# Listing full tiles by level, loading early results at a count, and the last norm on ScalarE and VectorE

## The chip, the cores and the metric

The kernel runs on one core of a Trainium2 chip. The metric is the device time of one execution in microseconds. Five engines work side by side, each through its own list of instructions in order: TensorE (PE: matmuls and transposes), VectorE (DVE), ScalarE (ACT), GpSimd (POOL) and SyncE (SP, which here only starts DMA transfers). They wait for one another by semaphores. ACT and POOL start DMA transfers too.

## The reference

Eight batches of 512 tokens with 128 channels pass through one layer. First comes an attention part (causal convolutions of three projections, normalised queries and keys, a triangular inverse in chunks of 64 tokens, a scan over chunks, a norm and an output projection); its result is added to the input and normalised. Then comes a mixture of experts, whose part of the reference, shortened, is:

```python
logits = x @ gate_w.T;  scores = sigmoid(logits)         # 4096 tokens, E = 64 experts
rw = _route(...)      # 4 of 8 groups of experts, then the 8 best experts of each token, weights normalised
expert_out = vmap(lambda g, u, d: silu(x @ g.T) * (x @ u.T) @ d.T)(Wg, Wu, Wd)   # 128 -> 88 -> 128
routed = einsum('eth,te->th', expert_out, rw)
out = layernorm(x + routed + shared_expert(x))           # mean and variance over the 128 channels, eps 1e-5
```

The gate's weights and its bias are drawn at eight times their first scale, so how many tokens an expert receives differs much from expert to expert. There are 4096 x 8 = 32768 pairs of a token and an expert.

## The kernel before

**Attention stage.** `walk_shared` runs the operations of all batches in the order of hand-set due times (`AT`, `CYCLE`), the same list on each engine. For each batch the router ranks its tokens in each expert; POOL then scatters the rows of that batch (`scatter`, L449 to L459), 32 indirect DMAs a batch, into `rows_dram`, where each expert has a region of its own with its rows in the order of the tokens. `carry` holds, per expert, where the next row goes; after the last batch it gives the number of rows of each expert.

**Listing.** When all counts are known, PE, DVE and a few constant matrices work out which rows each tile holds (L973 to L1076 on DVE, L1322 to L1363 on PE). A tile is a set of 128 rows in one of three forms: full (128 rows of one expert, 192 tiles), halved (two runs of 64 rows, 64 tiles) and quartered (four runs of 32 rows, 16 tiles); 272 tiles in all. Before the change the full tiles come in two groups: the first FORE = 160 are taken from the rows of batches 0 to 6, expert after expert, and the other 32 from what is left. Each group is counted by small matmuls (`counted`) and laid out by a pair of larger ones (`placed`: one into bank `pb` for the rows, one into `br` for the expert), with tables `below` and `wide` that DVE makes. `rows_of` turns the two banks into row and column numbers. The semaphore `row_done` lets SP load tiles, `wcol_done` 1 lets ACT copy weights, and PE goes on to the experts after `wcol_done` 2 and `id_done` 2 (L1361, L1362), when everything is listed.

**Experts.** Four tiles of one form make a quad; there are 68. `ORDER` (L58) gives their order: 12 full quads, then four times the same 14 (L55 to L57), in which nine full quads are mixed with four halved and one quartered. `STEPS` puts 10 steps of the shared expert for batches 3 to 7 among the first quads. In step n, PE turns the rows of quad n (L1413), multiplies quad n-2 by gate and up weights (L1399), and quad n-4 by down weights (L1378). SP loads the rows (L411) into a ring of four, ACT copies gate and up weights of each run (L651) and applies silu (L640), DVE works out the weights and places of the rows (L1104 to L1113), multiplies gate by up (L1124) and weights the result (L1089) into `y_sb`, a ring of four quads. POOL scatters it with four indirect DMAs a quad (L482), 128 rows of 512 bytes each, into `y_dram`, where each token has eight places. DVE may fill a ring slot again when the scatters from it have landed (L1088, semaphores `ys`).

**Last norm.** SP waits until all scatters have landed (L418), then loads the results of two times 128 tokens at a time, 1 MB a pair, 16 pairs, in a ring of eight (L424). DVE adds the eight places to four (L1135), PE sums these and the row itself in PSUM (L1424, L1428), DVE takes mean and variance (L672, L676) and adds eps (L1142), POOL raises to the power -0.5 (L442), DVE makes the shift (L680), ACT normalises (L663), SP stores (L431). On SP the store of pair u and the load of pair u + 8 follow one another.

Of the kernel before, what the change touches and what calls it, by code (L numbers as in the profile page):

```python
# [7 lines left out]
U32 = mybir.dt.uint32  # L8
# [6 lines left out]
P = 128  # L15
# [38 lines left out]
LEAD = 12  # L54
MIXED = [{"f": LEAD + 9 * m, "h": FULL_QUADS + 4 * m, "q": FULL_QUADS + HALF_QUADS + m}[kind] + k  # L55
         for m in range(4) for kind, k in (("h", 0), ("f", 0), ("f", 1), ("h", 1), ("f", 2), ("f", 3), ("q", 0), ("f", 4),
                                           ("f", 5), ("h", 2), ("f", 6), ("f", 7), ("h", 3), ("f", 8))]  # L57
# [26 lines left out]
K_ALL = K_SINK + 4 * YRING  # L84
# [33 lines left out]
LAST = len(STEPS)  # L118
STEP_QUADS = range(QUADS)
# [5 lines left out]
def block_program(nc, x_tok, x_chan, Wq, Wk, Wv, Wb, conv_q, conv_k, conv_v, g_rms, Wo, gate_wT, gate_bias,  # L125
                  experts, shared_guT, shared_downT, consts, masks, places, out):
    with ExitStack() as ctx:
# [36 lines left out]
        def by_tile(ap):  # L164
# [26 lines left out]
        xq = [part(4 * RW).rearrange("p (i c) -> p i c", c=RW) for _ in range(RING)]  # L191
        y_sb = [by_tile(part(512)) for _ in range(YRING)]
# [3 lines left out]
        below_e, below_f = part(FORE), part(FULL - FORE)  # L196
# [3 lines left out]
        n_col, n_fore, fore_in, full_in, all_in, full_rest, rest, half_in, quart = (part(2)[:, 0:1] for _ in range(9))  # L200
        fore_min, fore_before, full_min, full_before, half_min, half_before = (part(2)[:, 0:1] for _ in range(6))
        neg_fore, neg_rest, neg_full, neg_half, neg_both = (part(2)[:, 0:1] for _ in range(5))
        coef_e, coef_f, coef_h, coef_q, cum_e, cum_f = (part(2)[:, 0:1] for _ in range(6))
        cum_h, cum_q = [part(2)[:, 0:1] for _ in range(2)], [part(2)[:, 0:1] for _ in range(4)]
        wide_e, wide_f, wide_h, wide_q = (part(P) for _ in range(4))
# [3 lines left out]
        PAIRS, YIN, ROUT = B * NT // 2, 8, 6  # L209
        y4 = [part(2 * PLACES * D).rearrange("p (i j c) -> p i j c", i=2, j=PLACES) for _ in range(YIN)]  # L210
        y_half = [part(2 * 4 * D).rearrange("p (i j c) -> p i j c", i=2, j=4) for _ in range(2)]
        r2 = [part(2 * D).rearrange("p (i c) -> p i c", i=2) for _ in range(ROUT)]
        assert taken[0] <= ARENA, taken[0]
# [35 lines left out]
            ont_mm ont_done res_mm wo_mm st_done mv_done std_done rs_done ve_done rstd_done nmr_done x1_done x1t_mm x1t_done  # L249
# [4 lines left out]
            col_mm col_done ntl_done cum_mm cut_done rest_mm pad_done wide_done e_mm  # L254
# [91 lines left out]
        def _(sp):  # L346
# [70 lines left out]
            for n in range(4):  # L417
                sp.wait_ge(ys[n], 16 * 4 * (QUADS // YRING))  # L418

# [19 lines left out]
        def _(pool):  # L439
            def inverse_std(u):  # L440
                pool.wait_ge(S.ve_done, u + 1)
                pool.tensor_tensor(rstd[u % 2][:, 0:2], var_eps[u % 2][:, 0:2], minus_half[:, 0:2],  # L442
                                   ALU.pow).then_inc(S.rstd_done, 1)

# [39 lines left out]
            for u in range(PAIRS):  # L484
                if u >= 2:
                    pool.wait_ge(S.ln2_done, u - 1)
                inverse_std(u)

        @block.scalar
        def _(act):  # L490
# [167 lines left out]
            for u in range(PAIRS):  # L658
                act.wait_ge(S.nmr_done, B + u + 1)
                if u >= ROUT:  # L660
                    act.wait_ge(out_done[u % ROUT], 16 * (u // ROUT))
# [836 lines left out]
```

## Time and profile before

| | us |
|---|---|
| median of three runs | 836.98 (836.74 to 837.67) |
| span of the profiled execution, first to last instruction | 835.2 |
| PE busy | 690.9 (83%) |
| DVE busy | 451.4 (54%) |
| ACT busy | 365.3 (44%) |
| POOL busy | 530.1 (63%) |
| bytes moved by DMA | 98.49 MB |

The profiled execution's own time is taken as its span and the 1.78 us by which the median of the runs is longer. Each time in a row counts from the start of the span. Busy time of an engine leaves out the issue of instructions and waits. Idle time in front of an instruction is put down to what released it; "issue" means that nothing that the profile shows was waited for.

### The profile page before, as it was taken

The numbers are of one execution on the slowest core, as the hardware profiler recorded it, in microseconds if no ns is written. First come the engines' busy times: TensorE is split into PE (matmuls) and PEld (weight loads), VectorE is DVE, ScalarE is ACT, GpSimd is POOL, SyncE is SP. The second block draws the span as 40 slices with busy tenths as digits, with TensorE's granted clock in tenths as the row PEclk, the third lists the DMA queues.
The fourth block names the chain that finished last, engine by engine and source line by source line (L and its number), as shares of the span: only waits on it lengthen the run. The fifth ranks groups of instructions, "written<-read, shape, count | busy, mean of one in ns | idle before, by whom it ended". The sixth has DMA issues, their size and how long they took to land.

```text
span 835.2 us, 16706 instructions
## 1 busy us (share of the span) xinstructions
PE 690.9 (83%) x5000; PEld 600.3 (72%) x5000; DVE 451.4 (54%) x1487; ACT 365.3 (44%) x917; POOL 530.1 (63%) x552
## 2 busy tenths in 40 slices
PE   5689898989898987766899989979988987970495
PEld 3567676777677766543778989979988987970485
DVE  2246868676867676646665644534443433430384
ACT  1445454636454544241234664654644554430032
POOL 0000277777777777777777777777777777777231
PEclk9899999989998989967599999999997999895598
DMA  8202041414141413112544444444443444311795
GB/s 208 80 1 93 12 153 61 153 60 153 61 153 60 141 61 114 61 60 77 149 123 124 112 121 124 127 122 122 126 119 110 124 110 127 92 53 53 299 407 211
DMA packets 89946, 98.49 MB, mean 118 GB/s; under 512 B 21675, under 2 KB 73603, under 8 KB 89859
## 3 DMA queue, kind: packets, MB, share of 16 engines
q1 hardware_dynamic: 67043, 58.45, 24.5%
q0 software_dynamic: 20992, 37.78, 13.2%
q10 hardware_dynamic: 1824, 1.20, 0.5%
q8 instruction: 42, 0.69, 0.4%
q14 instruction: 45, 0.37, 0.1%
HBM read 55.03 MB, written 42.34 MB: 117 GB/s over the span
## 4 chain that ended last, share of the span: by engine, by line
PE 52%; DVE 11%; issue 8%; POOL 8%; DMA 8%; ACT 6%; SPq 5%; ACTq 0%; POOLq 0%; DVEq 0%
POOL y_dram L482 8%; PE pb L1179 5%; PE pa L1179 5%; PE fc L1154 4%; PE ba L1378 4%; DMA arena<-y_dram 4%; PE fc L1399 3%; PE fb L1399 3%; PE fb L1154 3%; DMA y_dram<-arena 3%; PE fa L1159 3%; PE bb L1378 3%; SPq L411 3%; PE ba L1159 2%; PE pa L1399 2%
## 5 line engine op out<-in xcount | busy, mean ns | idle before, releaser
L458 POOL DMA_INDIRECT rows_dram<-rows x256 | 253.6, 990 | 176.4 <-issue 173.8
L482 POOL DMA_INDIRECT y_dram<-arena x272 | 261.3, 961 | 83.5 <-issue 73.1
L651 ACT ACTIVATE arena<-weights 128x176 f32 x384 | 99.1, 337 | 11.0 <-DVE arena L1035 10.3
L640 ACT ACTIVATE arena<-fb 88x512 f32<-88x512 f32 x39 | 23.1, 593 | 100.9 <-PE fc L1399 90.8
L1179 PE MATMUL pa<-tap,xc 128*128 128x384 f32 (+1 forms) x128 | 54.6, 557 | 9.3 <-DVE tap L948 9.3
L1154 PEld LDWEIGHTS fc<-arena 128*128 128x128 f32 x384 | 48.6, 193 | 16.0 <-ACT arena L547 10.5
L1089 DVE TENSOR_TENSOR arena<-ba,arena 128x512 f32<-128x512 f32 x34 | 23.5, 691 | 67.0 <-DMA y_dram<-arena 52.6
L1154 PE MATMUL fc<-arena 128*128 128x128 f32 x384 | 52.1, 279 | 8.1 <-ACT arena L547 7.3
L1159 PE MATMUL fa<-const,arena 128*128 128x128 f32 x296 | 47.3, 284 | 9.5 <-DMA arena<-rows_dram 4.2
L1378 PE MATMUL bb<-weights,arena 88*128 x336 | 47.8, 293 | 7.3 <-DVE arena L1124 6.0
L1378 PE MATMUL ba<-weights,arena 88*128 x304 | 41.6, 286 | 14.7 <-DVE arena L1124 13.4
L729 DVE COPY_PREDICATED arena<-mask,fc 128x512 f32<-128x512 uint32 x40 | 29.2, 730 | 43.8 <-PE fc L1154 43.8
L1154 PE MATMUL fb<-arena 128*128 128x128 f32 x384 | 51.7, 278 | 0.8 <-DVE arena L729 0.8
L1154 PEld LDWEIGHTS fb<-arena 128*128 128x128 f32 x384 | 48.6, 195 | 4.7 <-DVE arena L729 1.2
L1159 PEld LDWEIGHTS fa<-const,arena 128*128 128x128 f32 x296 | 35.4, 147 | 22.7 <-issue 15.9
L543 ACT ACTIVATE arena<-fa 128x512 f32<-128x512 f32 x40 | 23.8, 596 | 63.4 <-PE fa L1159 63.4
L1378 PEld LDWEIGHTS bb<-weights,arena 88*128 88x128 f32 x336 | 44.0, 207 | 8.7 <-issue 8.7
L1378 PEld LDWEIGHTS ba<-weights,arena 88*128 88x128 f32 x304 | 38.0, 199 | 16.8 <-issue 16.8
L1399 PE MATMUL fc<-arena 128*88 128x128 f32 (+2 forms) x432 | 49.9, 270 | 0.0
L1399 PE MATMUL fb<-arena 128*88 128x128 f32 (+2 forms) x432 | 49.7, 270 | 0.0
L1089 DVE TENSOR_TENSOR arena<-bb,arena 128x512 f32<-128x512 f32 x34 | 23.5, 691 | 48.5 <-DMA y_dram<-arena 41.7
L640 ACT ACTIVATE arena<-pa 88x512 f32<-88x512 f32 x39 | 23.1, 593 | 55.9 <-PE pb L1399 46.7
(293 smaller groups left out, 1469.7 us busy)
## 6 DMA issues: line engine op xcount, KB each, us to landing
arena<-y_dram SPq DMA_DIRECT2D x16, 1024.0 KB, 11.9
arena<-rows_dram SPq DMA_DIRECT2D x192, 76.0 KB
weights<-experts SPq DMA_DIRECT2D x16, 608.0 KB, 6.5
arena<-rows_dram SPq DMA_DIRECT2D x128, 38.0 KB
y_dram<-arena POOLq DMA_INDIRECT x272
rows_dram<-rows POOLq DMA_INDIRECT x256, 2.3
xc<-x_chan SPq DMA_DIRECT2D x8, 256.0 KB, 3.8
x_res<-x_tok SPq DMA_DIRECT2D x8, 256.0 KB, 2.8
```

The source lines that it names most:

```text
L411: sp.dma_start(xq[q % RING][h * n:(h + 1) * n, i, :], rows_dram[bass.ds(at[h][i], n), :]).then_inc(xq_in[q % RING], 16)
L458: pool.indirect_dma_start(rows_dram, bass.IndirectOffsetOnAxis(ap=slot_of(a)[:, i, k:k + 1], axis=0), rows[:, NT * a + i, :], None).then_i ...
L482: pool.indirect_dma_start(y_dram, bass.IndirectOffsetOnAxis(ap=go_to[:, t:t + 1], axis=0), y_sb[q % YRING][:, i, :], None).then_inc(ys[q % ...
L640: act.activation(sil_t[m % 2][0:I, :], gate_of(m)[0:I, :], ACT.Silu).then_inc(S.sil_done, 1)
L651: ins = act.activation(w_here[n % 2][:, (parts(q) * i + h) * 2 * I:(parts(q) * i + h + 1) * 2 * I], weights[:, bass.ds(at[i], 2 * I)], ACT ...
L729: dve.copy_predicated(by_tile(inv), mask_of(k, 0), by_tile(fc[:, :])).then_inc(S.inv_done, 1)
L1089: dve.tensor_tensor(y_sb[q % YRING], by_tile(down_of(m)[:, :]), w_at[q % W_RING][:, :, 0].unsqueeze(2).broadcast_to([P, 4, D]), ALU.mult). ...
L1154: mm = pe.matmul(blk(ps, i), lhs(i), rhs(i), start=True, stop=True)
L1159: mm = pe.transpose(blk(ps, i), src(i), ident)
L1179: mm = pe.matmul(ps[:, 0:m], xc[n][:, at:at + P], tap[:, k, 0:m], start=(k == KS - 1), stop=(k == 0))
L1378: mm = pe.matmul(blk(down_of(m), i), blk(hid_of(q)[h], i)[0:I, :], weights[0:I, bass.ds(at[h][i] + 2 * I, D)], start=(h == 0), stop=(h == ...
L1399: mm = pe.matmul(to[:, c * cols:(c + 1) * cols], weights_of(q, c // parts(q), c % parts(q), k), xt_of(m)[:, c * cols:(c + 1) * cols], star ...
```

## The change

- **Full tiles level by level.** The two groups of full tiles become one of 192, in six levels: first the first full tile of each expert that has one, then the second of each, up to the fourth, then the rest from batches 0 to 6, then the rest of all. Each level has its own table and its own pair of matmuls, which add up in the two banks.
- **The end of the order.** The last 14 quads are no longer mixed: nine full ones, then halved, quartered, and three halved.
- **The early count.** `early_row` keeps the counts after batch 4. `late` is, per expert, its rows of batches 0 to 4 minus the rows in its full tiles; `over` is 1 where that is above 0. PE sums `over` over the experts, and `go_at`, per `ys` semaphore, is the count of the quads up to the last full one plus, where the sum isn't 0, the count of all others.
- **Loads of the results.** SP reads `go_at` into registers and waits for it, then loads pairs 0 and 1 into a part of the arena that is free by then, after PE's last matmul pairs 2 to 9 into the place of the weights, and after all scatters the others. From the ninth load on it waits for the half-sum that frees the ring slot, no longer for the norm.
- **The last norm.** ACT takes the square root (with eps as bias), DVE the reciprocal; POOL has no part in it. ACT issues the stores, each after the norm of the next pair.

The core of the diff (constants, allocations and the parts that only renumber semaphores are left out):

```diff
+MIX_END = [("f", k) for k in range(9)] + [("h", 0), ("q", 0), ("h", 1), ("h", 2), ("h", 3)]
+         for m in range(4) for kind, k in (MIX if m < 3 else MIX_END)]
+EARLY_BATCHES = 5
+FULL_DONE = max(q for q in range(QUADS) if ORDER[q] < FULL_QUADS) + 1
+WAYS = 6
...
 # SP
-            for n in range(4):
-                sp.wait_ge(ys[n], 16 * 4 * (QUADS // YRING))
...
-            for u in range(YIN):
-                load_result(u)
-            for u in range(PAIRS):
-                sp.wait_ge(S.ln2_done, u + 1)
-                sp.dma_start(out[u // 2, u % 2 * 2 * P:(u % 2 + 1) * 2 * P, :].rearrange("(i p) c -> p i c", p=P),
-                             r2[u % ROUT]).then_inc(out_done[u % ROUT], 16)
-                if u + YIN < PAIRS:
-                    load_result(u + YIN)
+            sp.wait_ge(S.go_at_done, 2)
+            at = [sp.value_load(go_at[0:1, n:n + 1], min_val=16 * 4 * (FULL_DONE // YRING), max_val=16 * 4 * (QUADS // YRING))
+                  for n in range(YRING)]
+            for n in range(YRING):
+                sp.wait_ge(ys[n], at[n])
+            sp.wait_ge(S.gu_mm, LAST_SHARED + 1)
+            for u in range(YFREE):
+                load_result(u)
+            sp.wait_ge(S.ye_mm, LAST)
+            for u in range(YFREE, YEARLY):
+                load_result(u)
+            for n in range(YRING):
+                sp.wait_ge(ys[n], 16 * 4 * (QUADS // YRING))
+            for u in range(YEARLY, PAIRS):
+                load_result(u)
...
 # POOL
-            for u in range(PAIRS):
-                if u >= 2:
-                    pool.wait_ge(S.ln2_done, u - 1)
-                inverse_std(u)
...
 # ACT
+            def store(u):
+                act.wait_ge(S.ln2_done, u + 1)
+                act.dma_start(out[u // 2, u % 2 * 2 * P:(u % 2 + 1) * 2 * P, :].rearrange("(i p) c -> p i c", p=P),
+                              r2[u % ROUT]).then_inc(out_done[u % ROUT], 16)
+            for n in range(PAIRS + 2):
+                if n < PAIRS:
+                    u = n
+                    act.wait_ge(S.mv_done, B + u + 1)
+                    if u >= 2:
+                        act.wait_ge(S.rs_done, B + u - 1)
+                    act.activation(std[u % 2][:, 0:2], mean_var[u % 2][:, 0:2, 1], ACT.Sqrt, bias=ln_eps[:, 0:1]).then_inc(S.std_done, 1)
+                if 0 <= n - 1 < PAIRS:
...
+                if 0 <= n - 2 < PAIRS:
+                    store(n - 2)
...
 # DVE, listing
+            dve.tensor_scalar(n_early[0:E], pa[0:E, 32:33], base, None, ALU.subtract)
...
+            dve.tensor_scalar(way_from[0:E, 0:WAYS - 1], unit[0:E, 0:WAYS - 1], way_from[0:E, WAYS - 1:WAYS], None,
+                              ALU.min).then_inc(S.ntl_done, 1)
+            dve.wait_ge(S.ntl_done, 4)
+            dve.tensor_tensor(way_size[0:E], way_from[0:E, 1:WAYS + 1], way_from[0:E, 0:WAYS], ALU.subtract)
+            dve.tensor_scalar(way_from_p[0:E], way_from[0:E, 0:WAYS], float(P), None, ALU.mult)
+            dve.tensor_scalar(way_neg[0:E], way_from[0:E, 0:WAYS], -1.0, None, ALU.mult).then_inc(S.ntl_done, 1)
+            dve.wait_ge(S.rest_mm, 1)
+            dve.tensor_copy(way_cum[0:E + 1], pa[0:E + 1, 40:40 + WAYS]).then_inc(S.cut_done, 1)
...
+            for k in range(WAYS):
+                dve.tensor_scalar(below_w[k][0:E + 1, :], unit[0:E + 1, full], way_cum[0:E + 1, k:k + 1], None, ALU.is_ge)
+                dve.tensor_scalar(wide_w[k][0:E + 1, :], share[0:E + 1, :], way_coef[0:E + 1, k:k + 1], float(P), ALU.mult,
+                                  ALU.mult).then_inc(S.wide_done, 1)
...
+            dve.scalar_tensor_tensor(out=late[0:E], in0=neg_full[0:E], scalar=float(PART), in1=n_early[0:E], op0=ALU.mult,
+                                     op1=ALU.add).then_inc(S.cut_done, 1)
...
+            dve.tensor_scalar(over[0:E], late[0:E], 0.0, None, ALU.is_gt)
...
+            dve.wait_ge(S.over_mm, 1)
+            dve.tensor_scalar(late[0:1], ba[0:1, 0:1], float(P), 1.0, ALU.mult, ALU.min).then_inc(S.go_at_done, 1)
+            dve.wait_ge(S.go_at_done, 1)
+            dve.scalar_tensor_tensor(out=go_at[0:1, :], in0=const[0:1, K_MORE:K_MORE + YRING], scalar=late[0:1, 0:1],
+                                     in1=const[0:1, K_FULL:K_FULL + YRING], op0=ALU.mult, op1=ALU.add).then_inc(S.go_at_done, 1)
...
 # DVE, last norm
-                    dve.tensor_scalar(var_eps[u % 2][:, 0:2], mean_var[u % 2][:, 0:2, 1], LN_EPS, None, ALU.add).then_inc(S.ve_done, 1)
...
+                    dve.reciprocal(rstd[u % 2][:, 0:2], std[u % 2][:, 0:2]).then_inc(S.rs_done, 1)
...
 # PE, listing
+            pe.matmul(pa[0:E, 32:33], early_row[:, :], share[:, 0:1], start=True, stop=True)
...
-            pe.matmul(pa[0:E, 4:5], const[0:E, K_CUM:K_CUM + E], fore_in[0:E], start=True, stop=True).then_inc(S.cum_mm, 1)
-            pe.wait_ge(S.cut_done, 3)
-            counted(8, full_rest, neg_fore)
-            pe.wait_ge(S.wide_done, 1)
+            pe.matmul(pa[0:E + 1, 40:40 + WAYS], const[0:E, K_CUM:K_CUM + E + 1], way_size[0:E], start=True, stop=False)
+            pe.matmul(pa[0:E + 1, 40:40 + WAYS], share[0:E, 0:E + 1], way_from_p[0:E], start=False, stop=True)
+            pe.matmul(pa[0:E + 1, 48:48 + WAYS], const[0:E, K_STEP:K_STEP + E + 1], way_neg[0:E], start=True, stop=False)
+            pe.matmul(pa[0:E + 1, 48:48 + WAYS], const[0:E, K_LESS:K_LESS + E + 1], way_size[0:E], start=False,
+                      stop=True).then_inc(S.rest_mm, 1)
-            placed(wide_e, [below_e], 0, E)
-            pe.wait_ge(S.cut_done, 9)
+            for k in range(WAYS):
+                pe.wait_ge(S.wide_done, k + 1)
+                rows_in = E + (k > 0)
+                pe.matmul(pb[:, 0:FULL], wide_w[k][0:E + 1, :], below_w[k][0:E + 1, :], start=(k == 0), stop=(k == WAYS - 1))
+                mm = pe.matmul(br[:, 0:FULL], way_share[0:rows_in, :], below_w[k][0:rows_in, :], start=(k == 0), stop=(k == WAYS - 1))
+            mm.then_inc(S.e_mm, 1)
+            pe.wait_ge(S.cut_done, 8)
             counted(16, half_in, neg_full)
-            placed(wide_f, [below_f], FORE, E + 1)
...
+            pe.matmul(ba[0:1, 0:1], over[0:E], share[0:E, 0:1], start=True, stop=True).then_inc(S.over_mm, 1)
```

## Rows read from the trace of the kernel before

**Rows 1.** The page's first line.
```profile
span 835.2 us, 16706 instructions
```

**Rows 2.** Groups by line, POOL: busy us, mean ns | idle before, releasers.
```profile
L482 POOL DMA_INDIRECT y_dram<-arena x272 | 261.3, 961 | 83.5 <-issue 73.1 <-DVE arena L1089 5.5 <-PE fc L1399 1.2
```

**Rows 3.** Timeline of POOL: start, us, instruction [idle before <-releaser].
```profile
431.22 0.96 POOL L482 DMA_INDIRECT y_dram<-arena  x1 [0.30 <-issue]
...
472.32 0.96 POOL L482 DMA_INDIRECT y_dram<-arena  x1 [0.92 <-DVE arena L1089]
...
774.76 0.96 POOL L482 DMA_INDIRECT y_dram<-arena  x1 [0.30 <-issue]
```

**Rows 4.** Timeline of DVE: weighted results of quads 8, 66 and 67.
```profile
470.87 0.69 DVE L1089 TENSOR_TENSOR arena<-ba,arena 128x512 f32<-128x512 f32 x1
...
751.78 0.69 DVE L1089 TENSOR_TENSOR arena<-ba,arena 128x512 f32<-128x512 f32 x1 [3.69 <-DMA y_dram<-arena]
756.84 0.69 DVE L1089 TENSOR_TENSOR arena<-bb,arena 128x512 f32<-128x512 f32 x1 [4.37 <-DMA y_dram<-arena]
```

**Rows 5.** Stretches: us, busy (count) of PE, PEld, DVE, ACT, POOL, PEclk, DMA, GB/s.
```profile
399.00:409.00 10.00, 7.76 (x47) 6.25 (x47) 7.27 (x48) 1.07 (x4) 7.56 (x9) 0.50 0.54 147
411.00:414.00 3.00, 3.00 (x15) 3.00 (x15) 0.68 (x4) 1.37 (x5) 2.39 (x3) 0.51 0.68 180
414.00:420.00 6.00, 6.00 (x57) 6.00 (x56) 3.26 (x8) 4.37 (x13) 4.47 (x6) 1.00 0.41 118
420.00:480.00 60.00, 60.00 (x440) 48.98 (x440) 38.17 (x91) 30.06 (x80) 45.07 (x48) 1.00 0.44 121
```

**Rows 6.** Timeline of the listing and of PE's first expert work.
```profile
396.14 0.20 DVE L981 TENSOR_SCALAR arena<-pa,const 64x1 f32<-64x1 f32 x1
...
399.19 0.88 PE L1338 MATMUL pb<-arena 64*128 64x160 f32 x2
...
399.87 0.74 PE L1339 MATMUL br<-arena,share 64*128 64x160 f32 x2
...
401.25 0.31 DVE L1034 TENSOR_TENSOR arena<-const,pb 128x160 f32<-128x160 f32 x1
...
409.20 1.09 PE L1159 MATMUL fa<-const,arena 128*128 128x128 f32 x4 [0.91 <-DVE arena L1035]
...
410.98 2.01 PE L1399 MATMUL fb<-arena 128*88 128x128 f32 x8
412.78 1.61 PE L1399 MATMUL fc<-arena 128*88 128x128 f32 x8
```

**Rows 7.** Timeline of the last norm: first loads, pair 15's half-sum, aggregate and norm.
```profile
777.08 6.63 SPq L424 DMA_DIRECT2D arena<-y_dram  x8
...
824.27 1.23 DVE L1135 TENSOR_TENSOR arena<-arena 128x1024 f32<-128x1024 f32 x1 [0.72 <-DMA arena<-y_dram]
...
828.39 0.25 DVE L676 BATCH_NORM_AGGREGATE mean_var<-stats 128x2 f32<-128x6 f32 x2
...
829.90 0.81 ACT L663 ACTIVATE arena<-fb,shift,rstd 128x128 f32<-128x128 f32 x2 [0.15 <-DVE shift L680]
```

**Rows 8.** Stretches, one in the last norm.
```profile
800.00:812.00 12.00, 10.88 (x89) 10.08 (x88) 9.56 (x35) 3.23 (x8) 2.77 (x4) 1.00 1.05 413
```

**Rows 9.** Groups by line and form, PE, 700 to 750: quartered and halved gate work.
```profile
L1399 PE MATMUL fc<-arena 128*88 128x32 f32 x32 | 4.9, 334 | 0.0
...
L1399 PE MATMUL pa<-arena 128*88 128x64 f32 x16 | 1.4, 241 | 0.0
```

**Rows 10.** Timeline of PE: down-projection of a halved quad.
```profile
732.19 1.95 PE L1378 MATMUL bb<-weights,arena 88*128 x16
```

**Rows 11.** Groups by line and form, ACT: the square root of the first norm.
```profile
L567 ACT ACTIVATE std<-mean_var,ln_eps 128x4 f32<-128x4 f32 x8 | 2.4, 297 | 5.1 <-DVE mean_var L676 5.1
```

**Rows 12.** One line's instructions: ACT's issue of the constants' load, 609 KB.
```profile
L598 ACTq DMA_DIRECT2D const<-consts x1: 454/454/454, 2.6 to 2.6; - x1
```

More of the change, by code:

```diff
@@ L118 @@
 LAST = len(STEPS)
+LAST_SHARED = max(n for n in range(LAST) if not isinstance(STEPS[n], int))
 STEP_QUADS = range(QUADS)
@@ L199, in block_program @@
         first_row, first_col, go_to = (part(TILES).bitcast(U32) for _ in range(3))
[L200 to L203, printed above, removed]
+        n_col, n_fore, n_early, all_in, rest, half_in, quart, late, over = (part(2)[:, 0:1] for _ in range(9))
@@ L204, in block_program @@
+        half_min, half_before, neg_full, neg_half, neg_both, coef_h, coef_q = (part(2)[:, 0:1] for _ in range(7))
+        way_from = part(WAYS + 2)[:, 0:WAYS + 1]
+        way_size, way_from_p, way_neg, way_cum, way_coef, way_min, way_before, way_left = (part(WAYS) for _ in range(8))
         cum_h, cum_q = [part(2)[:, 0:1] for _ in range(2)], [part(2)[:, 0:1] for _ in range(4)]
-        wide_e, wide_f, wide_h, wide_q = (part(P) for _ in range(4))
+        wide_h, wide_q, way_share = (part(P) for _ in range(3))
@@ L206, in block_program @@
+        early_row, go_at = part(E), part(YRING).bitcast(U32)
         assert taken[0] <= ARENA, taken[0]
         taken[0] = 0
[L209 to L213, printed above, removed]
+        PAIRS, YIN, YFREE, ROUT = B * NT // 2, 8, 2, 6
@@ new lines, in block_program, with late_part @@
+        YEARLY = EARLY_BATCHES * NT // 2
+        y4 = [part(2 * PLACES * D).rearrange("p (i j c) -> p i j c", i=2, j=PLACES) for _ in range(YFREE)]
+        taken[0] = 0
+        def late_part(n):
+            at = taken[0]
+            taken[0] += n
+            return weights[:, at:at + n]
+        y4 += [late_part(2 * PLACES * D).rearrange("p (i j c) -> p i j c", i=2, j=PLACES) for _ in range(YIN - YFREE)]
+        y_half = [late_part(2 * 4 * D).rearrange("p (i j c) -> p i j c", i=2, j=4) for _ in range(2)]
@@ L215, in block_program @@
+        r2 = [late_part(2 * D).rearrange("p (i c) -> p i c", i=2) for _ in range(ROUT)]
+        assert taken[0] <= E * WE, taken[0]
+        below_w = [arena[:, Y_AT + k * FULL:Y_AT + (k + 1) * FULL] for k in range(WAYS)]
+        wide_w = [arena[:, Y_AT + WAYS * FULL + k * P:Y_AT + WAYS * FULL + (k + 1) * P] for k in range(WAYS)]
+        assert WAYS * (FULL + P) <= 4 * YRING * P
         pad_row = sb("pad_row", [P, E], U32)
@@ L1043, in _ @@
             dve.wait_ge(S.e_mm, 1)
-            rows_of(fore, 0)
+            rows_of(full, 0)
             dve.wait_ge(S.rest_mm, 2)
@@ L1463 @@
     tile = np.arange(TILES)
-    group = np.digitize(tile, (FORE, FULL, FULL + HALVED))
-    unit = 4 * (tile - np.array((0, FORE, FULL, FULL + HALVED))[group])
+    group = np.digitize(tile, (FULL, FULL + HALVED))
+    unit = 4 * (tile - np.array((0, FULL, FULL + HALVED))[group])
     consts[:, K_TILE:K_TILE + TILES] = unit[None, :] + t[:, None] // PART
@@ L1469 @@
     consts[:, K_CHUNK:K_CHUNK + 2], consts[:, K_CHUNK + 2:K_CHUNK + 4] = -1.0 * chunk, chunk
-    consts[:, K_SINK:] = np.arange(4 * YRING)[None, :] * P + t[:, None]
+    consts[:, K_SINK:K_TURN] = np.arange(4 * YRING)[None, :] * P + t[:, None]
+    consts[0:E, K_TURN], consts[E, K_TURN] = STRIDE // PART, -E * (STRIDE // PART)
+    for n in range(YRING):
+        full, more = len(range(n, FULL_DONE, YRING)), len(range(n, QUADS, YRING)) - len(range(n, FULL_DONE, YRING))
+        consts[0, K_FULL + n], consts[0, K_MORE + n] = 16 * 4 * full, 16 * 4 * more
     masks = np.zeros((P, 2 * LEVELS, P), np.float32)
```

110 lines of the change are left out of this document (49 added, 61 removed).

## The prediction

> **What bounds the kernel now.** I read the table of engines and lines first, then GpSimd's (POOL's) rows in order of time, the stretches by engine around the two places where the change sits (the listing of the tiles and the last norm), and last the single rows there. The profiled span is 835.2 us [rows 1]; the three timed runs have a median of 836.98, 1.78 more for what lies around the span, and I carry that 1.78 unchanged.
>
> POOL is the bound of the expert stage. It issues 272 scatters of results, 961 ns each, and nearly all its idle time before them is 0.3 us of issue (73.1 of 83.5 us) [rows 2]. The first starts at 431.22, the one that opens quad 8 at 472.32, the last at 774.76 [rows 3]: 239 steps in 302.44 us, 1.265 each, 5.06 a quad. Its only wait that is longer than an issue is that at 472.32, 0.92 instead of 0.30, for VectorE's (DVE's) weighted result of quad 8, which starts at 470.87 [rows 3, 4]. So up to quad 8 POOL leans on the engines before it; after that it never waits. At the far end DVE is the one that waits for POOL's scatters to land (751.78 and 756.84) [rows 4].
>
> Ahead of quad 8 TensorE (PE) is the bound: from 420 to 480 it is busy 60.00 of 60.00 us [rows 5]. PE enters that stretch at 409.20, released by the last part of the tile listing [rows 6]. A microsecond added to the listing therefore goes PE, quad 8, POOL, end of kernel, with nothing between that gives it back.
>
> The last stage is bound by DMA: eight loads of result pairs start at 777.08, and the last pair's half-sum starts at 824.27 [rows 7]; between 800 and 812 the DMA engines are busy throughout (1.05) at 413 GB/s [rows 8].
>
> **The change, part by part.**
>
> *Does the early load happen?* SP's count for it is `go_at`, which is the count of the 63 quads up to the last full one only if `over` is 0 for all experts, that is, if every expert's rows of batches 0 to 4 lie inside its full tiles of 128 rows. Running the reference's router on its inputs gives the rows per expert: 1 to 1581, and 20 of the 64 experts have fewer than 128 rows, so no full tile at all, while 701 of their rows are of batches 0 to 4. Over the whole list 26 experts come out with `over` = 1. One is enough: `late` becomes min(26, 1) = 1, `go_at` becomes 1088 on each of the four semaphores, and that is the count of all 68 quads, the same that L418 waits for today. So pairs 0 and 1 are loaded when everything is scattered, as now. The trace can't show this; it rests on the inputs. Gain: 0.
>
> *The listing.* Removed: one matmul and three counting matmuls for the 32 full tiles after FORE, two steps of DVE between, one pair of placing matmuls with 160 columns and one with 32. Added: one matmul for the early count, four counting matmuls for all six levels, six tables of 65x192 and six of 65x128 on DVE, and twelve placing matmuls with 192 columns, all before `e_mm` 1. Today the first placing matmul starts at 399.19, 3.05 us and 10 dependent steps of DVE and PE after 396.14 [rows 6], 0.305 a step. The new chain to that point has 14 by my count: 4.3 us, so 400.4. Price of a placing matmul: at the low clock four gate matmuls with 128 columns (8 instructions) take 412.78 - 410.98 = 1.80 us [rows 6], 0.45 each, so 0.675 for 192 columns; half of that, 0.34, at the full clock. The granted clock is 0.50 from 399 to 409 (1.2 of 2.4 GHz); PE's next dense work begins at 409.20, is still at 0.51 in 411 to 414 and at 1.00 from 414 on [rows 5, 6], some 4.8 us after it began. I let the twelve do the same: 7 at the low clock (4.7 us), 5 at the full one (1.7), 6.4 in all, then 0.3 until DVE starts. Row numbers of the first group then start at 407.2 instead of 401.25 [rows 6]: **+6.0 us**. Bounds: all twelve at the full clock, 400.4 + 4.1 + 0.3 = 404.8, +3.5; all at the low one and as far apart as today's single pair (399.19 to 399.87, 0.68 for 160 columns, 0.82 for 192 [rows 6]), 410.5, +9.2. DVE's tables cost nothing beside them: 0.31 us for 128x160 today [rows 6], so about 0.65 a pair of tables against 0.68 or 1.35 for a pair of matmuls. What follows, halves, quarters, their row numbers, is DVE's chain and keeps its length; so PE starts at 415.2, POOL's quad 8 at 478.3, POOL's last scatter at 780.8. SP's and ScalarE's (ACT's) first loads and copies wait for the same row numbers and still come before PE's start, as now.
>
> *The order at the end.* The last 14 quads come as nine full ones, then halved, quartered, three halved. POOL's work is the same. PE's: a halved quad takes 2 x 1.4 for gate and up [rows 9], 1.95 for down [rows 10] and 0.6 of transposes (half of the 1.09 at the low clock [rows 6]), 5.4; the quartered one at most 2 x 4.9 [rows 9] + 3.9 + 0.6 = 14.3; together 35.9 against 5 x 5.06 = 25.3 on POOL, 10.6 more. PE's lead absorbs it: quad 67's result is ready at 757.5 [rows 4] for a POOL turn that starts at 774.76 - 3.8 = 771.0, 13.5 later. Cost 0; without that lead up to 10.6, which belongs to a rival. SP's 8 and 16 loads for these quads go out while PE works on quads four earlier.
>
> *The last norm.* POOL's pow and DVE's addition of eps go, a Sqrt on ACT (297 ns [rows 11]) and a reciprocal on DVE come. The 16 stores move from SP's queue past the loads onto ACT's, about 0.45 us of ACT each (the one row of ACT's issue at this size, 454 ns [rows 12]). Per pair ACT then has 0.30 + 0.81 + 0.45 = 1.56 us, below the DMA's 1.18 MB / 413 GB/s = 2.86, so nothing in the run. Loads from the ninth on no longer wait for the norm, but the DMA engines are full anyway: 0. In the last pair the order on ACT counts. Today: aggregate of pair 15 ends at 828.64, its norm ends at 830.71 [rows 7], 2.07 later, and SP stores at once. After: Sqrt (0.35 with its release), reciprocal and shift (ready at 0.5), norm of pair 14 (0.81), store 13 (0.45), norm of 15 (0.81), store 14 (0.45), so store 15 at 3.05: +1.0. Stores that no longer queue behind loads get ahead of the last ones: one more store, 0.13 MB, +0.4. Together **+1.4**; bounds -0.5 (ACT's issues free, and the 1.26 from 828.64 to the norm's start shrinks to Sqrt, reciprocal and shift, 0.8) and +2.5 (0.9 an issue). Here the Trainium skill weighs: "DMA: Bandwidth & Descriptors", section "Issuing engines are not separate DMA queues", says that DMAs issued from several engines run on the same 16 DMA engines and interleave, and that only issue time is saved. No row of this trace has both queues in a full stretch. By that page the +0.4 stands, and the third rival below is out.
>
> The waits that SP gains (`go_at`, `gu_mm`, `ye_mm`) have only result loads queued behind them. The early count's copy on DVE, two fills and nine more columns of constants are under 0.2 us in all, and I leave them out.
>
> **Sum:** 835.2 + 1.78 + 6.0 + 1.4 = 844.4 us.
>
> **Rivals.**
>
> 1. *The early loads do fire.* Place: SP after its last tile load; it decides as soon as `over` is 0 everywhere. Then loads start when quad 62 has landed, 751.78 [rows 4], not 777.08 [rows 7]: -25.3, plus 20 scatters of 64 KB that share the DMA engines, 1.31 MB / 413 GB/s = 3.2: -22.1. With +7.4 from above, 822.3 us. For it: POOL drains alone for 20 us while DMA is idle. Against it: the 20 experts without a full tile.
> 2. *The late start is regained.* PE's clock stays up through the listing, or POOL meets quad 8 with time in hand; only the tail's 1.4 stays: 838.4. For it: the low clock costs PE 4.8 x 0.5 = 2.4 us at its start. Against it: PE without a gap to 480 and POOL already waiting at 472.32.
> 3. *A queue of their own for the stores frees the loads.* Eleven or so stores, 1.4 MB, leave the loads' way: -3.5, and 836.98 + 6.0 + 1.0 - 3.5 = 840.5. Against it: one set of engines, already full.
> 4. *The five heavy quads starve POOL.* The lead of 13.5 isn't there at the end, and half of the 10.6 shows: 849.7.
>
> **Chances.** Forecast (840 to 849) 0.68; rival 1 0.08; rival 2 0.12; rival 3 0.06; rival 4 0.06. The range 838.0 to 849.0 takes in the listing's and the tail's bounds as far as they are likely together, rival 3, and rival 2's 838.4; outside it are rival 1 and the far ends. A measurement of this kernel can tell 0.2% from no change, 1.7 us: faster (below 835.3) 0.08, same 0.12, slower (above 838.65) 0.80, the sum of the forecast and rivals 3 and 4.
>
> **What would show it.** Right: the first result load still starts 1.4 us after POOL's last scatter; PE's first transposes for the experts stand near 415; POOL's longest wait is one for quad 8's result of some 6 us, and its last scatter starts near 781; the tail from that scatter to the end is 1 to 2 us longer. Wrong: a result load under POOL's last scatters (rival 1); POOL's quad 8 still near 472 (rival 2); POOL waits after 700 (rival 4); pairs less than 2.7 us apart in the tail (rival 3).

## The result and the profile after

The changed kernel takes 842.9 us (842.23 to 843.77, four runs) against 837.33 for the kernel before in the same series: 1.0071 of it, interval 1.0056 to 1.0086, or 5.6 us slower. Forecast were 844.4 us, in a range of 838.0 to 849.0. Two errors of opposite sign lie under this: the listing cost more than I gave it, and the last norm, which I had cost something, gained 2 us, at a place I had not looked at.

The page and POOL's group after: the span (before [rows 1]), then busy us, mean ns | idle before and what ended it (before [rows 2]).

```profile
span 842.0 us, 16789 instructions
...
L510 POOL DMA_INDIRECT y_dram<-arena x272 | 260.6, 958 | 91.4 <-issue 71.1 <-DVE arena L1139 14.8 <-PE fa L1210 1.5
```

POOL's own pace is as before; its wait for DVE's weighted results (L1139, L1089 before) has grown from 5.5 to 14.8 us, +9.3.

The listing in order of time (before [rows 6]): the count's matmul, the first placing matmuls, the last one, the first row numbers, PE's first transposes for the experts.

```profile
397.07 0.28 PE L1375 MATMUL pa<-share,carry 128*64 128x1 f32 x2
...
402.24 0.98 PE L1405 MATMUL pb<-arena 65*128 65x192 f32 x2 [1.23 <-DVE arena L1059]
...
409.36 0.85 PE L1405 MATMUL pb<-arena 65*128 65x192 f32 x2
...
410.00 0.85 PE L1406 MATMUL br<-arena 65*128 65x192 f32 x2
...
410.89 0.35 DVE L1079 TENSOR_TENSOR arena<-const,pb 128x192 f32<-128x192 f32 x1 [5.81 <-PE br L1406]
...
419.40 1.09 PE L1210 MATMUL fa<-const,arena 128*128 128x128 f32 x4 [0.81 <-DVE arena L1080]
```

The count's matmul before:

```profile
395.43 0.28 PE L1324 MATMUL pa<-share,carry 128*64 128x1 f32 x2
```

I read from the count's matmul, since the stage ahead of it ends at 394.72 to 397.80 in the profiles below, in no relation to the edits: before, 395.43 to 409.20 are 13.77 us; after, 22.33, that is **+8.56**. DVE waits 5.81 us of this for PE alone.

POOL after (before [rows 3]): its first scatter of results, the ones that open quads 4, 6 and 8, the last.

```profile
432.82 0.96 POOL L510 DMA_INDIRECT y_dram<-arena  x1 [0.30 <-issue]
...
457.93 0.96 POOL L510 DMA_INDIRECT y_dram<-arena  x1 [5.21 <-DVE arena L1139]
...
469.75 0.96 POOL L510 DMA_INDIRECT y_dram<-arena  x1 [1.98 <-DVE arena L1139]
...
481.67 0.96 POOL L510 DMA_INDIRECT y_dram<-arena  x1 [2.14 <-DVE arena L1139]
...
783.51 0.96 POOL L510 DMA_INDIRECT y_dram<-arena  x1 [0.30 <-issue]
```

POOL has still nothing to do with the delay when it starts, takes it in three bites while PE's lead is short, and never waits again: 302.44 us from quad 8 to the last scatter before, 301.84 after.

The tail on SP and DVE after (before [rows 7]): the first loads, pair 15's half-sum and its aggregate; then, on ACT, a norm with the issue of a store at the same time, the last norm and the last store.

```profile
785.90 0.92 SPq L449 DMA_DIRECT2D arena<-y_dram  x2
...
833.35 1.23 DVE L1185 TENSOR_TENSOR weights<-weights 128x1024 f32<-128x1024 f32 x1 [0.72 <-DMA weights<-y_dram]
...
837.48 0.25 DVE L715 BATCH_NORM_AGGREGATE mean_var<-stats 128x2 f32<-128x6 f32 x2
...
838.01 0.46 ACT L700 ACTIVATE weights<-fa,shift,rstd 128x128 f32<-128x128 f32 x1
838.01 0.38 ACTq L684 DMA_DIRECT2D out<-weights  x1
...
839.05 0.46 ACT L700 ACTIVATE weights<-fb,shift,rstd 128x128 f32<-128x128 f32 x1
839.54 0.38 ACTq L684 DMA_DIRECT2D out<-weights  x1
```

The first load comes 1.4 us after POOL's last scatter ends (784.47), so nothing was loaded early. From the first load to the last half-sum it is 47.2 us before and 47.45 after, from there to the aggregate 4.1 in both. The tail's gain of 2.0 us (58.1 before, 56.1 after, from first load to end) lies behind all that. This is POOL's last pow before:

```profile
828.98 0.69 POOL L442 TENSOR_TENSOR rstd<-var_eps,minus_half 128x2 f32<-128x2 f32 x1 [1.77 <-DVE var_eps L1142]
```

These are the instructions at the end of the program, by engine: name, count, duration ns min/median/max, start; before first, then after.

```profile
L127 PEldq DRAIN  x1: 2242/2242/2242, 825.6 to 825.6; - x1
L127 POOLq DRAIN  x1: 6035/6035/6035, 829.0 to 829.0; - x1
L127 DVEq DRAIN  x1: 199/199/199, 829.7 to 829.7; - x1
L127 ACTq DRAIN  x1: 837/837/837, 829.9 to 829.9; - x1
...
L127 SPq DRAIN  x1: 7/7/7, 832.9 to 832.9; - x1
```

```profile
L140 POOLq DRAIN  x1: 18843/18843/18843, 770.9 to 770.9; - x1
...
L140 SPq DRAIN  x1: 7/7/7, 841.7 to 841.7; - x1
```

Add start and length. Before, SP has seen its last store land by 832.9, but POOL's drain, behind its last pow (which ended at 829.67), ends only at 835.0, and the span ends at 835.2. After, POOL's drain ends at 789.7, and the span ends 0.3 us behind SP's. In both, the drain ends some 5.3 us after POOL's last work. The view of SP's waits had it in one row before, although it names another engine (PE's drain was over at 827.8): columns are who waited for whom, total us, times, longest.

```profile
SPq L127 <- PEq L127: 2.3, 1, 2.3
```

The Trainium skill ("VectorE: DVE Perf Modes", section "The DRAIN you can't avoid") tells of drains of a constant 12 ns or so on all five engines, from the code that the runtime puts ahead of and behind a kernel. SP's 7 ns are near that, POOL's 5 to 6 us aren't; whether the rows above, which carry a line of the kernel, are the drains that the page means, no run here shows.

### The profile page after: what moved, and what is told of

Read it like the earlier page. It is cut to its first block, busy times and chain, and to the rows that moved or that the text cites. A ratio compares the mean times of both kernels' runs of the same rounds, so it can differ in the third digit from the quotient of the medians.

```text
span 842.0 us, 16789 instructions
## 1 busy us (share of the span) xinstructions
PE 706.2 (84%) x5020; PEld 614.1 (73%) x5020; DVE 454.4 (54%) x1501; ACT 370.5 (44%) x934; POOL 514.6 (61%) x536
## 4 chain that ended last, share of the span: by engine, by line
PE 56%; DVE 10%; DMA 9%; issue 8%; POOL 7%; ACT 6%; SPq 4%; ACTq 0%; POOLq 0%; DVEq 0%
POOL y_dram L510 7%; PE pb L1230 5%; PE pa L1230 5%; PE fc L1205 4%; PE ba L1435 4%; SPq L439 4%; PE bb L1435 3%; PE fc L1456 3%; PE fb L1456 3%; DMA arena<-y_dram 3%; PE fa L1210 3%; PE fb L1205 3%; PE pa L1456 3%; PE pb L1456 2%; DMA weights<-y_dram 2%
## 5 line engine op out<-in xcount | busy, mean ns | idle before, releaser
L1435 PE MATMUL bb<-weights,arena 88*128 x344 | 51.6, 305 | 9.8 <-DVE arena L1174 8.3
L1435 PEld LDWEIGHTS bb<-weights,arena 88*128 88x128 f32 x344 | 47.4, 216 | 11.9 <-issue 11.9
L1139 DVE TENSOR_TENSOR arena<-ba,arena 128x512 f32<-128x512 f32 x34 | 23.5, 691 | 58.2 <-DMA y_dram<-arena 42.8
L567 ACT ACTIVATE arena<-fa 128x512 f32<-128x512 f32 x40 | 23.8, 596 | 63.4 <-PE fa L1210 63.4
L1139 DVE TENSOR_TENSOR arena<-bb,arena 128x512 f32<-128x512 f32 x34 | 23.5, 691 | 51.7 <-DMA y_dram<-arena 34.2
L1230 PE MATMUL pb<-tap,xc 128*128 128x384 f32 (+1 forms) x128 | 47.8, 497 | 0.0
L1435 PE MATMUL ba<-weights,arena 88*128 x296 | 39.6, 282 | 8.3 <-DVE arena L1174 8.0
```

Source lines behind the costliest of these rows:

```text
L1139: dve.tensor_tensor(y_sb[q % YRING], by_tile(down_of(m)[:, :]), w_at[q % W_RING][:, :, 0].unsqueeze(2).broadcast_to([P, 4, D]), ALU.mult). ...
L1230: mm = pe.matmul(ps[:, 0:m], xc[n][:, at:at + P], tap[:, k, 0:m], start=(k == KS - 1), stop=(k == 0))
L1435: mm = pe.matmul(blk(down_of(m), i), blk(hid_of(q)[h], i)[0:I, :], weights[0:I, bass.ds(at[h][i] + 2 * I, D)], start=(h == 0), stop=(h == ...
```

## The experiments

Theory: the listing carries the whole slowdown, through PE and POOL's quads 4 to 8; the order at the end costs nothing; the early loads stay away for the inputs' sake; the norm helps by taking POOL's drain off the end. Each time below stands beside the kernel before's in its own series (838.02 for the first four runs, 837.77 for the next four, 836.71 for the loads made to fire, 837.80 for the last version).

**The norm off POOL, nothing else.**

```diff
 # the kernel before; POOL's pow and DVE's var_eps go
+ act.activation(std[...], mean_var[...], ACT.Sqrt, bias=ln_eps[:, 0:1])
+ dve.reciprocal(rstd[...], std[...])
```

> The kernel before with one edit: the last norm's square root on ScalarE and its reciprocal on VectorE, nothing of it on GpSimd; stores and loads stay on SP as before. My theory: the kernel before ends not with its last store but with GpSimd, whose drain at the end of the program begins after its last pow (829.67) and ends at 835.0, 2.2 us after SP has seen its last store land (832.8). With no pow that drain starts after the last scatter and is long over, and the last norm ends some 0.3 us earlier after the aggregate, as in the changed kernel: -2.2 to -2.5, about 834.7 us. Rival A (what I predicted): ScalarE's order costs +1.0 in the last pair and the end is not GpSimd's: 838. Rival B (the stores' own queue gave the tail its 2.0): no change here, 837.2, and -2 only in the run that moves the stores as well.

Measured: 834.5 us, 0.9959 (0.9945 to 0.9973), -3.4. That is more than the 2.2 to 2.5 of the theory; in the profile the stretch from the last scatter to the end is 2.5 us shorter (57.96 for 60.44), and the rest, 0.7 between quad 8 and the last scatter, comes in kernels without this edit too (below). POOL's drain is over at 781.8 (761.4 and 20.42 us), SP's comes at 833.3, the span ends at 833.5:

```profile
L127 POOLq DRAIN  x1: 20422/20422/20422, 761.4 to 761.4; - x1
...
L127 SPq DRAIN  x1: 7/7/7, 833.3 to 833.3; - x1
```

My predicted step and rival B are out.

**The norm, the stores on ACT and the freed loads.**

```diff
 # the kernel before with the norm as above
-  sp.wait_ge(S.ln2_done, u + 1);  sp.dma_start(out[...], r2[u % ROUT])
+  act.wait_ge(S.ln2_done, u + 1); act.dma_start(out[...], r2[u % ROUT])   # after the next pair's norm
 # and SP issues the loads from the ninth on without a store or a norm between them
```

> The kernel before with the norm's edit and also the stores on ScalarE's queue and the loads freed from the norm; listing, order of the quads and the early count stay as before. Theory: the same -2.2 to -2.5 as with the norm alone (about 834.7 us), since from the first result load to SP's last wait the kernel before and the changed one took the same 55.8 us. Rival B: -2 here and 0 with the norm alone. The prediction's step: +1.4, 838.6.

834.9 us, 0.9967 (0.9954 to 0.9980): in the times no different from the norm alone. The stores' queue and the freed loads gain nothing. The profile even shows a small price: from the first load to the last half-sum it takes 47.49 us, with the norm alone 47.10 (more on this below).

**The new order of the last 14 quads alone.**

```diff
-  for m in range(4) for kind, k in MIX
+  for m in range(4) for kind, k in (MIX if m < 3 else MIX_END)
```

> The kernel before with the new order of the last 14 quads alone. Theory: nothing within 0.6 us (837.0), no wait of GpSimd for a weighted result after 700 us, because TensorE's lead absorbs the heavier quads. Rival: the five heavy quads at the end starve GpSimd, +5 (842), with waits of GpSimd past 700 us.

836.86 us, 0.9990 (0.9981 to 0.9999), 0.8 less. In the profile 0.6 of it lies between quad 8 and the last scatter (301.82 us for 302.44), and the run with the norm alone, which keeps the old order, has the same (301.76); so I don't call it a gain of the order. POOL's longest wait for a weighted result is 1.0 us and none over 0.4 comes past 700. The order costs nothing.

**All but the listing and the early count.**

```diff
 # the kernel before
+ the norm on ACT and DVE, the stores on ACT, the freed loads
+ for m in range(4) for kind, k in (MIX if m < 3 else MIX_END)
```

> The kernel before with the norm, the stores, the freed loads and the new order of the last 14 quads, but with the old listing and no early count. Theory: the listing carries the whole slowdown, so this stands at -2.2 to -2.8, about 834.4 us, and the changed kernel lies 8.5 us above it. Rival (the order at the end or the stores carry a part of the slowdown): this stands above 837.

835.57 us, 0.9969 (0.9958 to 0.9980). The changed kernel stands at 1.0071, so listing and count are worth 1.02%, 8.5 us. That is the theory's number; in the traces the last scatter stands 7.7 us further from the count's matmul (386.44 for 378.74), which the intervals of the times allow.

**A last instruction given back to POOL.**

```diff
 # the changed kernel, POOL after its last scatter
+ pool.wait_ge(S.mv_done, B + PAIRS)
+ pool.memset(last_word[:, :], 0.0)
```

> The changed kernel with one more instruction: after its last scatter GpSimd waits for the last pair's aggregate and clears a word that nobody reads. Theory (the end of the kernel before is GpSimd's drain): that drain again starts at about 838.1 and takes some 5.4 us, so the end goes from 842.0 to about 843.5 in the span, +1.5: 844.4 us, and the last row of the trace before the end is GpSimd's drain. Rival (the stores' queue shortened the tail): no change, 842.9.

844.93 us, 1.0077 (1.0063 to 1.0091), where the changed kernel has 1.0071 (1.0056 to 1.0086): the times alone don't separate them. The trace does: the clearing takes 0.10 us at 838.42, and the drain behind it ends at 843.8, 1.4 us after SP's; the span ends at 844.1.

```profile
L140 POOLq DRAIN  x1: 5418/5418/5418, 838.4 to 838.4; - x1
...
L140 SPq DRAIN  x1: 7/7/7, 842.4 to 842.4; - x1
```

**Two levels instead of six.**

```diff
-WAYS = 6
+WAYS = 2
```

> The changed kernel with two levels of full tiles instead of six (first the tiles of the first group, then the rest): four placing matmuls of 192 columns instead of twelve. Theory: eight matmuls fewer at the 0.64 us that each took at the low clock, -5.1, and all of it reaches the end: 837.8 us, 1.000 of before. Rival (the chain of steps ahead of the matmuls is what costs): -1 at most, 842.

838.53 us, 1.0008 (0.9999 to 1.0017): 0.63% or 5.3 us below the changed kernel. PE's expert work starts 16.81 us after the count's matmul, against 22.33, and POOL's last scatter stands 4.5 us earlier. The matmuls are the price, and it is passed on.

**One matmul for the expert numbers.**

```diff
+ below_s += below_w[k]                    # DVE, behind each pair of tables
- br += way_share x below_w[k]             # PE, six times
+ br  = way_share x below_s                # PE, once
```

> The changed kernel, same result and same six levels, but the six tables are added up on VectorE while TensorE works through the first six matmuls, and the expert numbers come from one matmul instead of six: seven placing matmuls instead of twelve. Theory: five matmuls at 0.64 us, and the first ones a little denser: -3.2 to -4.0, about 839.2 us. Rival: VectorE's five additions (about 0.35 each) come out on the path: -1.5, 841.4.

841.41 us, 1.0052 (1.0033 to 1.0072): -1.6, the rival's number and not mine, but the interval overlaps that of the changed kernel, so the time alone doesn't settle it. In the trace the listing is 2.34 us shorter (19.99), less than five matmuls at 0.64, and POOL's last scatter stands 1.2 earlier. DVE is now the pace: it waits only 0.34 us for PE ahead of the row numbers, against 5.81.

**Placing matmuls over 128 rows.**

```diff
- pe.matmul(pb[:, 0:FULL], wide_w[k][0:E + 1, :], below_w[k][0:E + 1, :], ...)
+ pe.matmul(pb[:, 0:FULL], wide_w[k][:, :], below_w[k][:, :], ...)      # rows from 65 on are zero in wide_w
 # br likewise, except its first matmul, which keeps 64 rows
```

> The changed kernel with its placing matmuls over all 128 partitions, the added rows zero, so that they feed TensorE as full a tile as the experts' transposes do. Theory C (the granted clock stayed at 0.50 because these matmuls fill only 65 of 128 rows): the clock is 1.00 before the last of the twelve, as it was 2.9 us after the experts' work began, the spacing falls from 0.64 to 0.32 us, -2 to -2.5 in the row numbers: 840.6 us. Theory D (rows are not what matters): clock 0.50 throughout, spacing 0.64, 842.9.

843.56 us, 1.0061 (1.0043 to 1.0078): no gain to be told from none, so theory C's time failed; but its mechanism is half there. Stretches of the changed kernel over the twelve matmuls and over PE's first expert work, then of this one over the twelve (columns as in [rows 5], PEclk third from the right):

```profile
402.20:410.80 8.60, 8.56 (x25) 7.28 (x25) 2.77 (x18) 0.00 (x0) 6.59 (x7) 0.50 0.23 74
419.40:422.40 3.00, 3.00 (x14) 2.77 (x15) 2.32 (x13) 1.88 (x6) 2.39 (x3) 0.50 0.72 201
422.40:428.00 5.60, 5.60 (x53) 5.60 (x52) 2.81 (x7) 4.21 (x13) 4.08 (x6) 1.00 0.53 140
```

```profile
402.40:409.00 6.60, 6.55 (x19) 5.71 (x20) 2.77 (x18) 0.00 (x0) 4.90 (x6) 0.50 0.22 70
409.00:410.10 1.10, 1.10 (x8) 0.88 (x6) 0.00 (x0) 0.00 (x0) 0.85 (x1) 0.96 0.20 71
```

With 65 rows the clock stays at 0.50 (1.2 GHz) through 8.6 us in which PE is busy 8.56; with 128 it is near 1.00 for the last three of the twelve. That shortens the listing by 1.10 us, and less than half of it, 0.49, reaches POOL's quad 8 (below).

**The same two kernels once more**, to see whether the rows or the moment decided.

> The changed kernel once more, for one question: do its twelve placing matmuls of 65 rows stay at the low clock in another profile? If the rows decide: granted clock 0.50 throughout again. If it is the moment at which they begin: 1.00 for some of them this time, as with 128 rows.

> The kernel with placing matmuls over 128 rows once more. If the rows decide: the clock is again near 1.00 before the last of the twelve, 6 to 7 us or less after the first. If it is the moment: it may stay at 0.50.

One time each, 842.3 and 844.14 us, which tell nothing; the stretches do. The changed kernel again, then the one with 128 rows:

```profile
400.20:408.90 8.70, 8.64 (x25) 7.36 (x26) 2.80 (x18) 0.00 (x0) 6.67 (x7) 0.50 0.23 75
```

```profile
402.90:409.40 6.50, 6.47 (x18) 5.62 (x19) 2.75 (x17) 0.00 (x0) 4.82 (x6) 0.50 0.23 73
409.40:410.50 1.10, 1.10 (x7) 0.88 (x6) 0.00 (x0) 0.00 (x0) 0.94 (x1) 0.98 0.20 71
```

Both as before: 65 rows stay at 1.2 GHz, 128 rows reach 2.4 for the last three matmuls. The two other runs with these twelve matmuls of 65 rows (a last instruction on POOL, loads made to fire) have 0.50 throughout as well. In these six profiles the clock went with the rows that the matmuls fill, not with the moment.

**The early loads made to fire.**

```diff
-  consts[0, K_MORE + n] = 16 * 4 * more
+  consts[0, K_MORE + n] = 0.0               # go_at = count of the 63 quads, whatever the inputs
+  result = from_x if u < YEARLY else y_dram[...]
```

This kernel reads input tokens in place of the results of pairs 0 to 9, with the same bytes per load, and so leaves their sums out of its output: it shows a time, not a version to use.

> The changed kernel with the count for the early loads fixed at that of the 63 quads up to the last full one, so that they fire whatever the inputs are; so that nothing is read before it is written, result pairs 0 to 9 are read from the input tokens (the same 1 MB each, same pattern) and not from the scattered results, which leaves their sums out of the output. Rival 1 of the prediction (the gain is there and only the condition keeps it away): the first load starts when the 63rd quad has landed, some 22 us before the kernel's last scatter, and pairs 0 to 9 are loaded beside the scatters of the last five quads: -20 to -22, 821 us. The other reading (loads of 1 MB delay the scatters that share the DMA engines, so that GpSimd ends later): half of it, -10, 833 us, with the last scatters further apart than 1.27 us.

821.88 us against 836.71, 0.9835 (0.9803 to 0.9867). Rival 1's price was 822.3. The first load starts at 758.66, 25.2 us before POOL's last scatter; POOL loses 2.4 us while the loads and their sums run beside it (304.19 instead of 301.84 us from quad 8 to the last scatter).

**A listing with which they can fire.**

```diff
-EARLY_BATCHES = 5;  WAYS = 6
+EARLY_BATCHES = 4;  WAYS = 3;  LATE_QUADS = 8
 # order: 12 full quads, four times (7 full, 4 halved, 1 quartered), then the last 8 full quads
+ cut_in = (n_early + 127) // 128 * 4                         # tiles that reach into batches 0 to 3
+ way_from = 0, min(fore_in, cut_in), min(cut_in, full_in), full_in
+ late = sum over experts of way_from[2] > 16 * (FULL_QUADS - LATE_QUADS)
```

> A version whose early loads can fire on these inputs, with the whole computation in place. Full tiles in three levels: those without a row of batch 7 that reach into batches 0 to 3, the others that reach into them, and those that hold rows of batches 4 to 7 alone; the halved and quartered quads all come before the last eight full quads; the early loads are for batches 0 to 3 and need that the first two levels fit into the 40 full quads ahead of those (143 tiles of 160 on these inputs); the norm as in the changed kernel. Theory: the listing costs six placing matmuls instead of twelve (about +4 against before), GpSimd's drain is out of the way (-2.2), and the loads of eight pairs lie under the last 32 scatters, whose 40 us they fit into: up to 8 x 2.86 = 22.9 less in the tail. 837.5 + 4 - 2.2 - 20 = 819 us. Rival: the halved and quartered quads, now nearer together, take TensorE's lead away and GpSimd waits for them: 5 to 10 of it lost, 824 to 829, with waits of GpSimd for weighted results between 500 and 740.

**822.75 us**, 0.9814 (0.9792 to 0.9835): 15.6 us below the kernel before, and by the two ratios 21.5 below the changed one. SP's loads; a stretch with loads (columns as in [rows 5]); scatters of POOL, one in that stretch and the last two; one of DVE's half-sums, which add a pair's eight places to four:

```profile
740.77 0.90 SPq L448 DMA_DIRECT2D arena<-y_dram  x2
754.82 3.22 SPq L448 DMA_DIRECT2D weights<-y_dram  x6
786.95 0.87 SPq L448 DMA_DIRECT2D arena<-y_dram  x2
```

```profile
754.00:766.00 12.00, 1.58 (x6) 0.99 (x5) 2.43 (x4) 0.00 (x0) 9.26 (x10) 0.50 0.86 322
```

```profile
763.66 0.95 POOL L509 DMA_INDIRECT y_dram<-arena  x1 [0.30 <-issue]
...
782.28 2.00 POOL L509 DMA_INDIRECT y_dram<-arena  x1 [0.30 <-issue]
784.58 0.96 POOL L509 DMA_INDIRECT y_dram<-arena  x1 [0.30 <-issue]
```

```profile
782.22 1.23 DVE L1185 TENSOR_TENSOR weights<-weights 128x1024 f32<-128x1024 f32 x1
```

The rival is out: POOL has no wait over 0.6 us past 477. The 3.7 us above my 819 have a place: from quad 8 to the last scatter it takes 307.70 us, 5.9 more than in the changed kernel, since six scatters such as that at 782.28 last 1.7 to 2.0 us. It isn't the loads beside them that the rows point to: the eight scatters from 754.82 to 763.66 run beside loads, the DMA engines 0.89 busy, and take 0.95 to 0.96 us each, while at 775 to 784, with the DMA engines at most 0.33 busy, four last 1.9 to 2.0. All six begin while DVE runs a half-sum and end 0.82 or 0.83 us after it, and so do the four slow scatters of the run before this one. No run moved the half-sums alone, so the cause rests on these ten rows. From the last scatter to the end it is 36.5 us instead of 58.5.

## Why the prediction was right, and where it was not, point by point

**What bounds it: right.** PE's start passes to POOL's quad 8, and that to the end. I looked for one wait of 6 us at quad 8; it came as 5.2, 2.0 and 2.1 at quads 4, 6 and 8, PE's start at 419.4 for 415, POOL's last scatter at 783.5 for 781. All counted from the count's matmul, in us:

| kernel | PE's expert start | PE at 1.2 GHz from there | quad 8 on POOL | last scatter |
|---|---|---|---|---|
| before | 13.77 | 4.8 | 76.89 | 379.33 |
| all but the listing | 13.73 | 4.9 | 76.90 | 378.74 |
| two levels | 16.81 | 5.2 | 80.13 | 381.91 |
| one matmul for the experts | 19.99 | 5.4 | 83.41 | 385.24 |
| 128 rows | 21.23 | 4.3 | 84.11 | 386.17 |
| changed | 22.33 | 3.0 | 84.60 | 386.44 |

Quad 8 follows PE's start by 62.3 to 63.4 us, and half of the difference in the third column accounts for that spread. In the changed kernel the clock rose at 422.4, 3.0 us after PE's start, and before at 414.0, 4.8 after [rows 5]; 1.8 us less at half speed are 0.9, and quad 8 moved by 7.71 where PE's start had moved by 8.56. In the run with 128 rows PE starts earlier, but its clock rises at about the same time as in the changed kernel (0.63 in 422 to 423), so about half of its gain is given back. That is a part of rival 2 that I had at nothing: between the listing and quad 8 something does give time back.

**No early load: right.** The price of rival 1 came out too, 822.3 for 821.88, but not its parts: the loads gave 20.3 us in the profiles (22.7 in the tail less 2.4 on POOL) where I had 22.1, and the sum that I took it from was 1.5 too high. The cause, `over` = 1, was tested from both sides: with the count's second term put at 0 the loads fire, so the sum of `over`, which that term hangs on, was not 0 in the changed kernel; and with an order and levels that keep the condition they fire too.

**The listing: the term that was too small.** I put the first row numbers 6.0 us later; it was 8.0 (13.82 from the count's matmul instead of 5.82). The chain to the first placing matmul was 1.4 longer (forecast 1.2). The step that failed is "I let the twelve do the same: 7 at the low clock, 5 at the full one". All twelve ran at 1.2 GHz. From the first of them to the row numbers it took 8.65 us, 1.9 more than forecast; five times 0.675 - 0.34 are 1.7 of that. The size of one was right (0.64, and 0.8 to 0.93 for the first three). And "what follows keeps its length" failed by 0.56: the row numbers to PE's start took 7.95 before and 8.51 after. My upper bound, +9.2, was the one with all twelve at the low clock, and lay nearer than the value I took.

**The order at the end: right at 0.** Quad 67's result was ready at 769.04 for a turn of POOL at 779.73: a lead of 10.7 where it had been 13.4. It shrank by 2.7, not by 10.6.

**The last norm: wrong in sign**, +1.4 forecast, -2.0 measured. Three parts: ACT's order, +1.0, was wrong, because the stores' issue runs beside the activations (838.01 for both) and the last norm ends 1.8 us after the aggregate (837.73 to 839.51) instead of 2.07. The +0.4 for stores ahead of the loads was about right: from the first load to the last half-sum it takes 47.10, 47.19 and 47.23 us in the three profiles with the stores on SP, and 47.45 to 47.89 in the nine with stores on ACT and all loads behind the last scatter. These two, -0.3 and +0.3, cancel, so that from the first load to SP's drain it is 55.8 us before and after. And "SP stores at once", the end, left out that POOL's drain ended after SP's: -2.0 to -2.2 was missing from the sum. From the last scatter to the end it is 60.4 and 60.5 us in the two profiles with the pow on POOL, 60.3 with the last instruction given back, and 58.0 to 58.8 in the nine others without early loads. For the rule cited there, that DMAs of several engines interleave on the same DMA engines (the Trainium skill, "DMA: Bandwidth & Descriptors", "Issuing engines are not separate DMA queues"), there is now a stretch with loads on one queue and stores on the other, 800 to 812 (before [rows 8]):

```profile
800.00:812.00 12.00, 11.50 (x99) 11.09 (x98) 10.40 (x35) 5.27 (x15) 0.00 (x0) 1.00 1.03 409
```

409 GB/s, and 413 with one queue: it agrees, and rival 3 is out.

**The sum.** On the profiled spans: +1.6 ahead of the listing, +8.6, -0.9 given back by the clock, -0.6 from quad 8 to the last scatter, -2.0: 6.8 with the roundings. The first and the fourth are differences between profiles that kernels without the listing show as well. On the spans the forecast was 0.6 us too high (842.6 for 842.0), because +3.4 too much in the tail outweighed what the listing lacked; the other 0.9 of the 1.5 is that the profiled execution took 843.77 us where the median is 842.9. That two errors of 3.4 and 2.6 us had opposite signs is luck: the path through PE and POOL was understood, the end of the program was not.

## What to carry to other kernels

Before the tail of a kernel is priced, add start and length of each engine's last instruction: the end may belong to an engine that did a little late work and then drains. A condition that must hold for every one of 64 experts has to be tried on real counts, and an order that puts the parts which need not be complete last can make it hold. A run of small matmuls behind a pause is priced at the low clock unless a row shows such matmuls at the high one. And work that is moved under another engine's has to be watched for what it does to that engine, row by row: here the half-sums, not the loads, stood beside every slow scatter.

## What the runs showed of the hardware

- GpSimd's drain at the end of the program ended 5.3 to 5.4 us after its last work in four kernels (before, changed, norm alone, last instruction given back), after scatters, a pow and a memset alike; the other engines' took 0.01 to 2.2 us. Why it takes that long, no run shows.
- Twelve f32 matmuls of 65 rows (one of 64) and 192 columns, with TensorE busy 8.56 of 8.60 us, left the clock at 1.2 GHz in four profiles of four; the same over 128 rows saw it rise 6.5 and 6.6 us after the first, in two of two.
- Indirect scatters of 64 KB took 0.95 to 0.96 us of GpSimd beside 1 MB loads as without them. Ten took longer, 1.07 to 2.00 us, in the two kernels with early loads; each began during a half-sum of VectorE (128x1024 f32, both inputs and the output in SBUF, 1.2 us) and ended 0.82 or 0.83 us after it. They lost 2.3 us in one kernel and 5.8 in the other.
